# Three attention layers: keys and softmax reciprocals moved from TensorE to DMA, fewer transfers and an earlier value product in the second

**Profile.** One profiled execution on the slowest core, in us unless ns is written; L12 is line 12 of the kernel. 1 busy time (PEld: TensorE's weight loads), 2 busy tenths in 40 slices (PEclk: granted clock), 3 DMA queues, 4 the chain that ended last, 5 costly groups with the idle time before them and its releaser, 6 DMA issues. The chain is left out here.

```text
span 1900.2 us, 28806 instructions
## 1 busy us (share of the span) xinstructions
PE 1621.5 (85%) x10068; PEld 976.5 (51%) x10200; DVE 1175.9 (62%) x2189; ACT 1035.2 (54%) x1842; POOL 1176.0 (62%) x910
## 2 busy tenths in 40 slices
PE   2788899998989987688889999999976899998658
PEld 0466565565655553334555555555432866664323
DVE  7357667666767766384476666766644575565363
ACT  1247665766666666132276666666641476665151
POOL 6536776667677566225489888888752365665251
PEclk9898999999999989799999999999988999998879
DMA  2214544454453354420234444443341265554420
GB/s 111 105 59 104 136 84 122 105 118 110 101 135 89 78 112 98 114 114 1 95 90 127 128 114 101 111 128 93 90 89 56 67 128 119 113 111 91 100 99 23
DMA packets 245615, 188.51 MB, mean 99 GB/s; under 512 B 23472, under 2 KB 237104, under 8 KB 238304
## 3 DMA queue, kind: packets, MB, share of 16 engines
q1 hardware_dynamic: 241104, 148.40, 33.5%
q10 hardware_dynamic: 4368, 38.28, 5.8%
HBM read 76.48 MB, written 1.05 MB: 41 GB/s over the span
## 5 line engine op out<-in xcount | busy, mean ns | idle before, releaser
L917 POOL TENSOR_TENSOR l1x_probs<-l1x_exp,l1x_probs 128x768 bf16<-128x768 f32 x128 | 233.3, 1828 | 122.8 <-ACT l1x_probs L680 122.7
L672 ACT ACTIVATE l1x_exp<-psum,l1x_exp_bias,l1x_q_scale 128x768 f32<-128x768 f32 x128 | 126.9, 991 | 209.7 <-DVE l1x_exp_bias L838 209.2
L836 DVE TENSOR_REDUCE l1x_score_max<-psum 128x1 f32<-128x768 f32 x128 | 122.0, 953 | 134.5 <-PE psum L33 134.3
L917 POOL TENSOR_TENSOR l2x_probs<-l2x_exp,l2x_probs 128x512 bf16<-128x512 f32 x128 | 162.9, 1279 | 48.5 <-ACT l2x_probs L680 48.4
L31 PE MATMUL psum<-round_weights_hi,context_T_hi 128*128 128x256 bf16 (+1 forms) x640 | 174.5, 273 | 15.6 <-PEq L1483 6.1
L927 POOL TENSOR_TENSOR round_weights_lo<-round_weights,round_weights_hi 128x1024 bf16<-128x1024 f32 (+1 forms) x60 | 124.1, 2073 | 85.0 <-ACT round_weights_hi L705 84.9
L33 PE MATMUL psum<-round_weights_hi,context_T_lo 128*128 128x256 bf16 (+1 forms) x640 | 174.4, 272 | 0.0
L32 PE MATMUL psum<-round_weights_lo,context_T_hi 128*128 128x256 bf16 (+1 forms) x640 | 174.4, 272 | 0.0
L672 ACT ACTIVATE l2x_exp<-l2x_exp,l2x_exp_bias 128x512 f32<-128x512 f32 x128 | 92.2, 721 | 132.8 <-DVE l2x_exp_bias L832 132.3
L917 POOL TENSOR_TENSOR l3x_probs<-l3x_exp,l3x_probs 128x768 bf16<-128x768 f32 x64 | 115.9, 1819 | 66.6 <-ACT l3x_probs L680 66.6
L680 ACT ACTIVATE l1x_probs<-l1x_exp 128x768 bf16<-128x768 f32 x128 | 137.0, 1070 | 0.9
(11 more groups left out here) (393 smaller groups left out, 5058.3 us busy)
## 6 DMA issues: line engine op xcount, KB each, us to landing
l1x_pT<-l1x_prob_blocks SPq DMA_DIRECT2D x512, 96.0 KB, 2.3
l2x_pT<-l2x_prob_blocks SPq DMA_DIRECT2D x512, 64.0 KB, 2.0
l3x_pT<-l3x_prob_blocks SPq DMA_DIRECT2D x256, 96.0 KB, 2.3
round_weights<-l_qkv_dram ACTq DMA_DIRECT2D x12, 1536.0 KB, 6.1
l1x_wo_raw<-l_wo_dram ACTq DMA_DIRECT2D x7, 1024.0 KB, 4.8
l2x_wo_raw<-l_wo_dram ACTq DMA_DIRECT2D x7, 1024.0 KB, 5.1
round_weights<-l_qkv_dram SPq DMA_DIRECT2D x4, 1536.0 KB, 10.4
l3f_w_raw<-l_w_dram SPq DMA_DIRECT2D x6, 1024.0 KB, 13.1
```

The lines of the kernel that those rows point to most:

```text
L672: act.activation(E[:], E[:] if self.rope else c.ps[:, lo:hi], ACT.Exp, bias=self.bias[:, i:i + 1], scale=scale, accum_out=self.sums[:, i:i ...
L836: dve.reduce_max(top, c.ps[:, lo:hi], AX.X).then_inc(self.max_done, 1)
L917: pool.tensor_tensor(low, self.E[u % 3][:], high, ALU.subtract).then_inc(self.p_lo, 1)
```

**Timings so far.**

| what | before |
|---|---|
| median of 3 runs | 1901.1 us (1899.57 to 1902.16) |
| the profiled execution's own time | 1902.1 us |
| its span in the profile | 1900.2 us |
| PE busy | 1621.5 us (85%) |
| VectorE busy | 1175.9 us (62%) |
| ScalarE busy | 1035.2 us (54%) |
| GpSimd busy | 1176.0 us (62%) |
| DMA | 188.51 MB, mean 99 GB/s |

**Task.**

```python
x = x + tanh(g_xattn[0]) * quantised_product(layernorm(x), ctx)     # layer 0
x = x + tanh(g_ffn[0]) * lora_experts(layernorm(x))
x = x + tanh(g_xattn[1]) * attention(layernorm(x), ...)  # first:  8 key heads x 4 queries, 128 wide, rms-normed q and k, 768 keys
x = x + tanh(g_ffn[1]) * sparse_rows(layernorm(x))
x = x + tanh(g_xattn[2]) * attention(layernorm(x), ...)  # second: 8 x 4 heads, 128 wide, rotated q and k, mask, 512 keys
x = x + tanh(g_ffn[2]) * gated_lora(layernorm(x))
x = x + tanh(g_xattn[3]) * attention(layernorm(x), ...)  # third:  4 x 4 heads, 96 wide, 768 keys
x = x + tanh(g_ffn[3]) * routed_experts(layernorm(x))

def attention(x, ctx, wq, wk, wv, wo):
    q, k, v = x @ wq, kv_rows @ wk, kv_rows @ wv       # and norm or rotation of q and k
    p = softmax(q @ k.T * scale)
    return (p @ v) @ wo
```

**Change tried.** In all three attentions the eight matmuls that spread a quad's reciprocals go, and ScalarE's copy of them; instead one DMA gathers the four columns of reciprocals into one partition and a second copies that row to the other partitions. The keys of an attention are now held as one float32 tile of interleaved high and low words, and the scores read the words with a stride. In the first and third attention the keys are turned by VectorE's block transpose and four DMAs a half instead of TensorE transposes; the query weights' features are reordered on the host to match. In the second attention TensorE still turns the keys, but writes their columns in another order (the mask's columns are reordered on the host), so that a quad's probabilities take four DMAs instead of sixteen, and the value product begins eight slots after the quad's first scores instead of twelve. The output's low word goes from GpSimd to VectorE, and the output product starts five slots after the value product's first slot instead of three. GpSimd makes the low words of the normed keys in the first attention. Semaphores of loads are shared among the feed-forward parts.

```diff
-        self.END = self.U + self.PV + 6
-
+        self.PV = 8 if rope else 12
+        self.END = self.U + self.PV + 8
+
+        self.PT = 64 if rope else 256
         self.job_pieces = (3, 2, 4, 1, 3, 2, 4, 1) if latents else (3, 3, 2, 0, 3, 3, 2, 0)
         self.block_slots = (1, 3, 5, 6, 8) if latents else (1, 3, 5, 7)
-        self.turn_slots = (9, 10, 13) if rope else (9, 13)
...
+        self.turn_slots = (7, 10, 13) if rope else ()
+        self.key_block_slot = 10 if norm else 7
         self.pv_pieces = (2, 2, 2, 0) if latents else (2, 2, 0, 0)
         self.pv_last = 2 if latents else 1
...
     def pe_scores(self, pe, u):
...
-        if u % 8 == 0:
-            self.wait(pe, self.turn_lo, self.XN * H + 2)
-        elif u % 4 == 0:
-            self.wait(pe, self.turn_lo, self.XN * (H + 1))
+        if u % 8 == 0 and not self.rope:
+            self.wait(pe, self.k_turned, 64 * (H + 1))
+            self.wait(pe, self.job_dve, self.NBLK * (H + 1))
+        elif u % 4 == 0 and self.rope:
+            self.wait(pe, self.turn_lo, 3 * H + t + 2)
         self.wait(pe, self.max_done if self.rope else self.exp_done, u - self.SLOTS + 1)
         lo, hi = self.score_cols(u)
         q = [w[0:HD, h, t * P:(t + 1) * P] for w in self.qT[H % 2]]
         for at in range(0, self.NK, BANK):
             end = min(at + BANK, self.NK)
-            last = three(pe, c.ps[:, lo + at:lo + end], q, [w[0:HD, at:end] for w in self.kT[H % 2]], True, True)
+            keys = self.word_parts(self.kT[H % 2][0:HD, at:end])
+            last = three(pe, c.ps[:, lo + at:lo + end], q, keys, True, True)
...
     def pe_values(self, pe, q, piece):
         c, HD = self.c, self.HD
         if piece == 0:
-            self.wait(pe, self.p_turned[q % 3], 256 * (q // 3 + 1))
-            self.wait(pe, self.recip_saved, q + 1)
+            self.wait(pe, self.p_turned[q % 3], self.PT * (q // 3 + 1))
+            self.wait(pe, self.o_made, q)
             self.wait(pe, self.job_dve, self.NBLK * (q // 2) + self.KVB)
         v = self.v[q // 2 % 4]
         high, low = self.word_parts(self.pT[q % 3][:, piece, :])
...
-    def pe_recip(self, pe, q):
-
-        self.wait(pe, self.recip_done, 3 * q + 3)
-        self.wait(pe, self.o_made, q)
-        for h in range(GROUP):
-            i = (4 * q + h) % self.UNITS
-            for part in range(2):
-                last = pe.matmul(self.c.bank(4, P, self.HD, at=h * P),
-                                 self.recip_parts[part][:, i:i + 1].to_broadcast([P, self.HD]), self.c.ident16[:],
-                                 start=part == 0, stop=part == 1)
-        last.then_inc(self.recip_made, 1)
...
@@ -575,24 +565,24 @@
             if 0 <= s < self.U:
                 self.pe_scores(pe, s)
             if s % 4 == 0:
-                for q in self.quad_at(s, self.PV + 4):
-                    self.pe_output(pe, q, 2, s)
-                    self.pe_output(pe, q, 3, s)
-            else:
                 self.pe_value_pieces(pe, s)
+            for q in self.quad_at(s, self.PV + 6):
+                self.pe_output(pe, q, 2, s)
+                self.pe_output(pe, q, 3, s)
+            if self.norm:
+                for H in self.half_at(s, 11):
+                    self.pe_query_sums(pe, H, s)
             for k, at in enumerate(self.turn_slots):
                 for H in self.half_at(s, at):
-                    self.pe_turn(pe, H, k, s)
+                    self.pe_turn(pe, H, k)
             for p in self.pieces_at(s):
                 if p == first_x:
                     ln.tensor_turn(pe)
                     ln.wait_parts(pe)
                 self.pe_piece(pe, p)
-            if s % 4 == 0:
+            if s % 4:
                 self.pe_value_pieces(pe, s)
-            for q in self.quad_at(s, self.PV - 1):
-                self.pe_recip(pe, q)
-            for q in self.quad_at(s, self.PV + 3):
+            for q in self.quad_at(s, self.PV + 5):
                 self.pe_output(pe, q, 0, s)
                 self.pe_output(pe, q, 1, s)
...
             act.activation(high, made, ACT.Copy, scale=float(HD) ** -0.5).then_inc(self.job_act, 1)
 
+    def key_parts(self, H):
+
+        return self.word_parts(self.key_words[H % len(self.key_words)][:].rearrange("p i n -> p (i n)"))
...
+    def act_key_high(self, act, H):
+
+        self.wait(act, self.k_rows, H + 1)
+        self.wait(act, self.k_blocks, H)
+        act.activation(self.key_parts(H)[0], self.key_rows[:].rearrange("p i n -> p (i n)"), ACT.Copy)\
+           .then_inc(self.k_hi, 1)
+
...
-    def act_recip(self, act, q):
-
-        self.wait(act, self.recip_made, q + 1)
-        act.activation(self.recip_sb[0:self.HD, :], self.c.bank(4, BANK, self.HD), ACT.Copy)\
-           .then_inc(self.recip_saved, 1)
-
...
+    def dve_key_blocks(self, dve, H):
+
+        if self.norm:
+            self.wait(dve, self.k_lo, H + 1)
+        else:
+            self.wait(dve, self.job_dve, self.NBLK * H + self.KVB)
+        self.wait(dve, self.k_turned, 64 * H)
+        dve.transpose(out=self.key_blocks[:].rearrange("p j i b -> p i j b"),
+                      in_=self.key_words[H % len(self.key_words)][:].rearrange("p i (j b) -> p i j b", b=32))\
+           .then_inc(self.k_blocks, 1)
+
     def dve_turn(self, dve, H, k):
 
...
     def dve_recip(self, dve, q):
 
         cols = slice(4 * q % self.UNITS, 4 * q % self.UNITS + 4)
-        high, low = (w[:, cols] for w in self.recip_parts)
         self.wait(dve, self.exp_done, 4 * (q + 1))
         dve.reciprocal(self.recip[:, cols], self.sums[:, cols]).then_inc(self.recip_done, 1)
-        self.wait(dve, self.recip_done, 3 * q + 1)
-        dve.tensor_copy(high, self.recip[:, cols]).then_inc(self.recip_done, 1)
-        self.wait(dve, self.recip_done, 3 * q + 2)
-        dve.tensor_tensor(low, self.recip[:, cols], high, ALU.subtract).then_inc(self.recip_done, 1)
 
     def dve_blocks(self, dve, u):
...
+    def dve_output_low(self, dve, q):
+        high, low = (o[0:self.HD, :] for o in self.oT[q % 2])
+        self.wait(dve, self.o_hi, q + 1)
+        dve.tensor_tensor(low, self.o_sb[0:self.HD, :], high, ALU.subtract).then_inc(self.o_lo, 1)
 
...
-    def pool_output_low(self, pool, q):
-        high, low = (o[0:self.HD, :] for o in self.oT[q % 2])
-        self.wait(pool, self.o_hi, q + 1)
-        pool.tensor_tensor(low, self.o_sb[0:self.HD, :], high, ALU.subtract).then_inc(self.o_lo, 1)
+    def pool_key_low(self, pool, H):
+        self.wait(pool, self.k_hi, H + 1)
+        high, low = self.key_parts(H)
+        pool.tensor_tensor(low, self.key_rows[:].rearrange("p i n -> p (i n)"), high, ALU.subtract)\
+            .then_inc(self.k_lo, 1)
...
         for i in range(4):
+            src = self.blocks[q % 2][32 * i:32 * i + 32].rearrange("a (j k) h b -> a j k (h b)", j=4)
+            cols = slice(i * P, (i + 1) * P)
+            if self.rope:
+                sp.dma_start(self.pT[q % 3][:, :, cols], src).then_inc(self.p_turned[q % 3], 16)
+                continue
             for j in range(4):
-                src = self.blocks[q % 2][32 * i:32 * i + 32].rearrange("p (k j) h b -> p j k (h b)", j=4)[:, j]
-                dst = self.pT[q % 3][32 * j:32 * j + 32, :, i * P:(i + 1) * P]
-                sp.dma_start(dst, src).then_inc(self.p_turned[q % 3], 16)
+                sp.dma_start(self.pT[q % 3][32 * j:32 * j + 32, :, cols], src[:, j]).then_inc(self.p_turned[q % 3], 16)
+
+    def sp_keys(self, sp, H):
+
+        n = 32 * self.KB
+        self.wait(sp, self.k_blocks, H + 1)
+        self.wait(sp, self.scored, 8 * (H - 1))
+        for i in range(4):
+            src = self.key_blocks[32 * i:32 * i + 32].rearrange("a j k b -> a j (k b)")
+            sp.dma_start(self.kT[H % 2][0:self.HD, i * n:(i + 1) * n], src).then_inc(self.k_turned, 16)
+
+    def sp_recip_row(self, sp, q):
+
+        cols = slice(4 * q % self.UNITS, 4 * q % self.UNITS + 4)
+        row = self.spread[q % 2][0:1, :].rearrange("p (n h) -> p n h", h=GROUP)
+        self.wait(sp, self.recip_done, q + 1)
+        self.wait(sp, self.o_made, q - 1)
+        sp.dma_start(row, self.recip[:, cols]).then_inc(self.recip_row, 16)
+
+    def sp_recip_spread(self, sp, q):
+
+        row = self.spread[q % 2]
+        self.wait(sp, self.recip_row, 16 * (q + 1))
+        sp.dma_start(row[1:self.HD, :], row[0:1, :].unsqueeze(1).to_broadcast([1, self.HD - 1, GROUP * P])).then_inc(self.recip_spread[q % 2], 16)
 
     def sync(self, sp, loads):
         for dst, src in loads:
             sp.dma_start(dst[:], src).then_inc(self.extra_loaded, 16)
         self.load_qkv(sp, 1)
         self.load_wo(sp, 0)
-        for q in range(self.Q):
-            self.sp_quad(sp, q)
+        for s in range(-self.LEAD, self.END):
+            if not self.rope:
+                for H in self.half_at(s, self.key_block_slot + 1):
+                    self.sp_keys(sp, H)
+            for q in self.quad_at(s, 6):
+                self.sp_quad(sp, q)
```

(131 more changed lines are left out.)

65 lines of the change are left out of this document (17 added, 48 removed).

**Effect.** The edit cost 17.1% of the run time.

The time went from 1901.3 to 2225.5 us (medians of 4 runs each; after, 2223.5 to 2228.6), a ratio of 1.171 (95% interval 1.169 to 1.173): 324 us slower, where 106 us faster was forecast.

A forecast was written before the change was run, and what follows sets the result against it. TensorE was taken to bound the attentions: 89 us of reciprocal matmuls, 24 us of key transposes and 25 us of waiting made about 138 us removed. Less a quarter for new limits, about 106 us remained: 1795 us, range 1735 to 1855.

The forecast's parts named there:

- The row of reciprocals copied to the other partitions: All three attentions: DMA carries a 2 KB row of reciprocals to each quad's other partitions; no time of its own given.
- a quarter of the gain: Whole kernel: VectorE's in-order waits and later transfers eat a quarter of 138 us, leaving about 106 us.
- The strongest way to the other side is the second attention: Second attention: transfers 6 us late in each of 32 quads return 192 us, about 1955 us; slower 0.11.
- The price of the eight matmuls: Three attentions: TensorE's matmuls spreading reciprocals cost 1.11 us each quad, so 89 us over 80 quads go.
- the key transposes' 24 us: First and third attention: TensorE's key transposes, 0.166 us each, 24 halves of six, make 24 us that go.
- TensorE sets the pace: Attentions: TensorE busy 533 of 600 us in the first, 436 of 470 in the second; removing its work shortens the span.
- The wait for the output's low word: First attention: TensorE waits before the output product, mostly for GpSimd's low word; 25 us of some 54 counted as removed.
- 138 us: Whole kernel: total removed, from reciprocal matmuls (89 us), key transposes (24 us) and the output product's wait (25 us).
- a slot of the second attention: Second attention: a slot is 3.7 us, so turned probabilities and two chained transfers must land within some three slots, 11 us.

**Why the prediction was wrong.**

The change took eight matmuls a quad and the key transposes of two attentions off TensorE and gave their work to DMA and VectorE. The forecast was 1795 us (1735 to 1855) from 1901 us; it became 2226 us.

**The main cause** is the DMA that copies a quad's row of reciprocals from one partition to the other 127. Where nothing runs beside it, it moves 23 to 27 GB/s, so its 254 KB take some 10 us by estimate, while the quad had lasted 14 to 20 us. With this copy cut to 16 partitions, and every transfer, wait and order kept, the kernel took 1910.8 us, so 315 of the 324 us lost are the time of that one transfer; with the reciprocals spread by TensorE again and both new transfers gone it took 1886.1 us. It acts in two ways that the waits show. In the second attention VectorE stands up to 9.7 us a quad in front of the product that needs the reciprocals, 173 us in 560, and holds up all that is behind it. In the first SyncE issues the next quad's 16 transfers behind the copy in 18.2 us instead of 10.5, VectorE waits 77.9 us in 550 for its turned blocks to leave, and the quad grows from 19.6 to 22.7 us. The mean busy share of the 16 DMA engines, 48% there, does not show it: while the copy ran alone that share was below a tenth, and what stood behind it in the queue waited.

**"The row of reciprocals copied to the other partitions" had no duration in the sum.** This is the step that failed. The prediction put the new transfers under "a quarter of the gain", some 32 us for all 80 quads together with other new limits, and named the row's 2 KB, not the 254 KB that a copy to 127 partitions makes of it, and not that all of it comes out of one partition. That matters: in the same trace this transfer out of one partition ran at 23 to 27 GB/s, and those out of many at 140 to 162. By 254 KB at 27 GB/s the sum would have held 9.6 us a quad, and the direction would have been in doubt.

**Spreading the copy over more DMA engines does not help.** In transfers of 112 and 15 rows from the same partition the kernel took 2241 us, with SyncE's transfers keeping the 16 engines busy 57% of the span instead of 35% for the same bytes. With 15 rows copied first and the last 112 then read from those 16 partitions, the 224 KB landed in 4.4 us instead of 10.6, and the kernel took 1979 us. The Trainium skill, "DMA: Bandwidth & Descriptors", section "Why a DMA increments its semaphore by 16 and not by 1", says that the number of engines is the largest up to 16 that divides the slowest dimension (other than 1) of both sides, and that 127 partitions therefore get one; the busy share below a tenth during the copy, and of 60 to 90% with 112 rows, agrees. That more engines would make this copy shorter does not follow from the rule, and the 10.6 us that the 112 rows took decide against it. The Trainium skill, "SBUF — State Buffer", section "Door 1: The DMA port swizzle", gives 27.6 GB/s, measured with 1 MiB, for partitions 0 to 3, which share one port; the copy's 23 to 31 GB/s, on one engine or many, lie around it.

**"The strongest way to the other side is the second attention": the place was right, the price was for one attention of three.** The prediction put 192 us there, for transfers that land 6 us late. It lost 148 us (19.0 instead of 14.2 us a quad), but the first and third attention, for which it named no danger and which leave the copy five slots, lost 95 and 45 us. Five slots of slack did not hide a transfer that holds up the queue behind it. With the value product at twelve slots again, the copy left long, the kernel still took 2197 us: the second attention then waited for the queue, its next four transfers issued in 11.6 to 16.7 us.

**The price of the eight matmuls, 15.6 us for 14 quads, was nearly twice too large.** The prediction added the rows of the high and the low words, 7.8 us each. But these matmuls start 55 ns apart and last 220 ns each, so that the two rows are largely the same time. The first two of a quad, and the busy time of them all (both words) from 300 to 600 us and in the whole run:

```profile
439.81 0.22 PE L546 MATMUL psum<-identity_bf,l1x_exp_recip_hi 128*128 128x128 bf16 x1
439.86 0.22 PE L546 MATMUL psum<-identity_bf,l1x_exp_recip_lo 128*128 128x128 bf16 x1
```

```profile
300.00:600.00 300.00, 8.54 (x112) 7.43 (x112) 0.98 0.47 110
0.00:1900.00 1900.00, 49.82 (x640) 42.60 (x640) 0.94 0.40 99
```

TensorE was busy 8.5 us with them, not 15.6, and 50 us in all 80 quads, not 89. With the key transposes' 24 us at most 74 us could go, and not 113. Against the loss of 324 us this is small; without the copy it is a large part of what is missing from the forecast.

**"TensorE sets the pace", so that work taken from it shortens the span: this fits the second attention, and in the first the gain went into another wait.** The best of the runs, with the copy cut to 16 partitions and the value product of the second attention at twelve slots, took 1867.5 us, 34 us below before, a third of the 106 us forecast; it leaves most of the copy out. Its profiled execution has TensorE busy 1583.0 us instead of 1621.5 and idle 279 us as before, so the span fell by as much as TensorE's work. In the second attention TensorE is busy 362 of 380 us there, 361 before, and the quad fell from 14.23 to 13.92 us. No run tests this by itself.

Two things kept the gain small besides. In the second attention the value product at eight slots waits for the probabilities, 43 us in all (with the copy cut, 1910.8 us at eight slots and 1867.5 at twelve). In the first, one wait took another's place, and the quad fell only from 19.61 to 19.49 us. The wait for the output's low word, 46 us in 600, went, and TensorE instead waits for the queries' low words from VectorE; the waits of 200 to 750 us with the copy cut to 16 partitions:

```profile
PE psum L31 <- DVE l1x_qT_lo L786: 42.3, 13, 6.2
```

Before the change this wait was 2.0 us in 600. VectorE had been given the output's low word and the keys' block transpose, and it is busy 396 of 500 us there instead of 344. That its longer list, in order, is the reason is argued from these rows; no run took it apart, and VectorE itself waits there 23.4 us for ScalarE in front of the same low words (30.6 us before).

Three smaller slips of the prediction decide nothing. A quarter off 138 us leaves 104, not 106; a slot of the second attention was 3.56 us by its quads, not 3.7; and the rows gave VectorE, ScalarE and GpSimd 31 to 34% of the first attention free, not a fifth to a third.

**What to carry to other kernels.**

Give every new transfer its own duration before any share of DMA time is believed, from its source's partitions as well as its bytes: by the rates of these traces 254 KB out of one partition at 27 GB/s take 9.6 us, a quad's whole 1.5 MB of probabilities at 150 GB/s 10.5 us. A slow transfer costs those that stand behind it in the same queue, so look at the issue time of the next ones, and at slices of DMA traffic with a low share and a low rate. Work moved from one engine to another can come back as a wait for that engine, as VectorE's new work did here. And before the rows of two groups are added, look whether their instructions run at the same time, as these matmuls did.

**What the runs showed of the hardware.**

A copy of one partition's 2 KB row to many partitions ran at 23 to 27 GB/s with a busy share below a tenth (127 rows) and mostly at 27 to 31 GB/s with one of 60 to 90% (112 and 15 rows); of the ways tried with all rows copied, only more source partitions made it faster (4.4 instead of 10.6 us for 224 KB). I had not expected that SyncE's issue of the transfers behind it would stretch too, from 10.5 to 18.2 us for 16 of them.

The granted clock, the mean of stretches at 1.2 and at 2.4 GHz, fell where TensorE waited more: to 0.89 of full speed in the first and second attention after the change, from 0.96 and 0.99 before, and it was 0.97 from 200 to 700 us with the copy cut to 16 partitions. Some of the longer quads is that clock, but in these runs it came and went with the copy's waits.
